# Loads moved ahead of their stages in parts, and both attentions' products reordered, in a two-layer graph transformer

**Profile.** The page is one execution under the profiler, slowest core; times in us unless marked ns, Lnnn a source line. Parts: engine busy times, 40 slices in busy tenths (PEclk is TensorE's granted clock), DMA queues, the critical chain, the costliest instruction groups (busy, mean ns, idle before and its releaser), DMA issues. The chain is left out here.

```text
span 4132.4 us, 40676 instructions
## 1 busy us (share of the span) xinstructions
PE 3419.3 (83%) x12665; PEld 1915.8 (46%) x12666; DVE 2336.9 (57%) x3369; ACT 1329.5 (32%) x2843; POOL 2030.4 (49%) x1879
## 2 busy tenths in 40 slices
PE   6888886999945899649378599999999983899994
PEld 6875432343313454345365244444444443345552
DVE  8762275889877677630221488888888853001111
ACT  0121003444420000121121177777777752100000
POOL 2767765666643777747577444444444412000002
PEclk9998998999977999859698799999999996899997
DMA  2001027777766877535311333333333314232322
GB/s 83 3 6 40 3 46 176 199 206 203 208 150 154 229 216 213 142 118 177 104 10 10 76 93 94 94 95 92 91 91 92 93 43 162 103 129 105 139 85 82
DMA packets 240721, 460.24 MB, mean 111 GB/s; under 512 B 103561, under 2 KB 114145, under 8 KB 240320
## 3 DMA queue, kind: packets, MB, share of 16 engines
q0 software_dynamic: 120000, 305.04, 28.6%
q1 hardware_dynamic: 120575, 153.32, 11.6%
HBM read 408.84 MB, written 48.61 MB: 111 GB/s over the span
## 5 line engine op out<-in xcount | busy, mean ns | idle before, releaser
L2498 PE MATMUL edges_sum_p<-edges_msg,edges_hot 128*125 128x512 f32 x1408 | 618.8, 592 | 1.6 <-DVE all_XT L2363 1.6
L2286 POOL DMA_INDIRECT edges_rows_g<-T,edges_idx x352 | 462.8, 1315 | 152.0 <-issue 82.5
L170 POOL DMA_INDIRECT rec<-sent_recs,sent_place x330 | 403.7, 1223 | 200.2 <-issue 103.2
L170 POOL DMA_INDIRECT rec<-sent_recs,all_place x320 | 386.8, 1209 | 167.5 <-issue 104.4
L1209 POOL DMA_INDIRECT gat_xl<-XL,gat_recs x360 | 347.2, 964 | 200.0 <-issue 106.9
L1531 PE MATMUL sums_sum_p<-gat_xl,sums_hot 128*125 128x512 f32 x720 | 402.7, 652 | 40.5 <-issue 37.6
L2498 PEld LDWEIGHTS edges_sum_p<-edges_msg,edges_hot 128*125 128x125 f32 x1408 | 256.6, 187 | 301.4 <-issue 301.4
L1813 PE MATMUL moe_up_p<-moe_xt,moe_W 128*128 128x512 f32 (+10 forms) x1280 | 394.5, 470 | 1.1 <-ACT moe_xt L1834 1.1
L2485 PE MATMUL edges_w_p<-edges_wf,edges_ht 128*128 128x512 f32 x704 | 320.8, 599 | 3.8 <-ACT edges_w_p L2434 3.8
L2422 ACT ACTIVATE edges_msg<-edges_msg,edges_recs 128x128 f32<-128x128 f32 x1056 | 317.8, 387 | 3.4 <-DVE edges_msg L2352 3.4
L1813 PEld LDWEIGHTS moe_up_p<-moe_xt,moe_W 128*128 128x128 f32 x1280 | 238.2, 191 | 160.5 <-issue 92.5
(11 more groups left out here) (469 smaller groups left out, 6084.9 us busy)
## 6 DMA issues: line engine op xcount, KB each, us to landing
moe_W<-in_L_ffn_W SPq DMA_DIRECT2D x16, 1024.0 KB
moe_W<-in_L_ffn_w_gate SPq DMA_DIRECT2D x8, 2048.0 KB, 7.8
moe_W<-in_L_ffn_w_up SPq DMA_DIRECT2D x8, 2048.0 KB, 12.4
moe_W<-in_L_ffn_w_down SPq DMA_DIRECT2D x8, 2048.0 KB, 18.2
scores_rows_r<-scores_rows SPq DMA_DIRECT2D x15, 750.0 KB
moe_rows<-moe_zeros SPq DMA_DIRECT2D x1, 6400.0 KB, 18.4
gat_xl<-XL,gat_recs POOLq DMA_INDIRECT x360, 3.8
edges_rows_g<-T,edges_idx POOLq DMA_INDIRECT x352, 3.6
```

What stands on the lines that cost most here:

```text
L170: self.nc.gpsimd.indirect_dma_start(out=self.dram[:, :], out_offset=IndirectOffsetOnAxis(ap=self.place[:, j:j + 1], axis=0), in_=self.recs ...
L2286: nc.gpsimd.indirect_dma_start(out=rows_g[:, b, q, :], out_offset=None, in_=table[:, :], in_offset=IndirectOffsetOnAxis(ap=idx[:, b, q:q + ...
L2498: last = nc.tensor.matmul(sum_p[0:TR, part * 512:(part + 1) * 512], hot[:, b, q], msg[:, b, q, F1 + part * 512:F1 + (part + 1) * 512], sta ...
```

**Starting point.**

| stretch, us | stage | what it shows |
|---|---|---|
| 310 to 529 | first attention | 142 record sends |
| 530 to 623 | node table, layer 0 | VectorE's last operation ends at 623.25 |
| 623 to 1196 | edge scores | VectorE 50 to 56 busy of each 60 us |
| 1196 to 1276 | edge weights | VectorE alone |
| 1276 to 1799 | edge sums | TensorE 51 to 60 busy of each 60 us, GpSimd 45 |
| 1799 to 1980 | first mixture | GpSimd 47 busy of 60 us (1860 to 1920) |
| 1980 to 2035 | collecting, table T1 | 10 gathers and 16 record sends |
| 2035 to 2323 | second attention | 186 record sends |
| 2323 to 2362 | convolution, setup | loads, clears, norms |
| 2362 to 3350 | convolution, edges | TensorE 60 busy of each 60 us |
| 3480 to 4132 | second mixture | TensorE 59.7 busy of each 60 us |

**Task.**

```python
# layer 0, graph operator: attention over the edges into a node
m = leaky_relu(x_l[src] + x_r[dst], 0.2)
alpha = einsum('ehc,hc->eh', m, att)
w = exp(alpha - segment_max(alpha, dst)[dst]); w = w / segment_sum(w, dst)[dst]
out = elu(segment_sum(w[:, :, None] * x_l[src], dst) + bias) + x
# layer 0, attention: phi = elu + 1
KV, K_sum = einsum('bhnd,bhne->bhde', k_phi, v), k_phi.sum(axis=2)
y = (q_phi @ KV / (q_phi . K_sum)) @ W_out + b_out
# layer 0, mixture: the best of 8 experts, relu, with biases b1 and b2
# layer 1, graph operator: h = softplus(f_ij @ Wf1 + bf1) - log 2;  W = (h @ Wf2 + bf2) * rcut
#   messages of x[src], Y1 * r_ij / |r_ij| and W, summed by node, then two small products
# layer 1, attention: phi(v) = exp(-|v|^2 / 2) * exp(min(v @ omega, 50)), the same sums, no bias
# layer 1, mixture: the best 2 of 8 experts, silu(g) * u
```

**Patch.**

- The second attention's four weight matrices are loaded by ScalarE's queue while the first mixture's last experts run, into tiles that live through both stages. The convolution's filter weights, its zeroed sums and its constants are made within the second attention, and the vectors' lengths are applied to the records within the edge sums.
- In both attentions TensorE issues the next tile's product between a product and the one that needs its copy.
- In `edge_scores` the records come in three parts; GpSimd waits for `added` and for ScalarE's copy of the linear part in place of `scored`; the residual is added in one operation; the scores are loaded back by parts in the order of nodes while scoring goes on. The bf16 rows of `XR` are 512 wide and no longer 520.
- `edge_weights` finds the maximum within a partition by a scan forward and one back over its result, takes the exponential before the carries are known, and multiplies by a factor.
- The first mixture's second bias is added by VectorE in place of a product of one row. Sends of layer 1 by stage: 36, 14, 88, 24 and 158, before 26, 8, 84, 16 and 186. One `clear_semaphores` is added ahead of the node table.

```diff
+class MixWeights:
+    def __init__(self, s, wq, wk, wv, wo):
+        self.W = [s.sb(n, [P, KC, D]) for n in ("Wq", "Wk", "Wv", "Wo")]
+        self.rows = [wq, wk, wv, wo]
+        self.loaded = s.pool_dma_sem("mix_weights")
+        self.n_loads = 16 * 4 * KC
+    def load(self, eng):
+        for W, rows in zip(self.W, self.rows):
+            for c, r in enumerate(rows):
+                eng.dma_start(W[:, c], r).then_inc(self.loaded, 16)
...
+    def load(self, sp):
+        Wf1, bf1, Wf2, bf2 = self.args
+        sp.wait_ge(self.wf1_zero, 1)
+        for q in range(Q):
+            first = q * REC1 + REC1 - F_RBF
+            sp.dma_start(self.wf1[first:first + F_RBF, q], Wf1).then_inc(self.loaded, 16)
+        sp.dma_start(self.wf2_in[:], Wf2[:, 0:4 * F1]).then_inc(self.loaded, 16)
+        sp.dma_start(self.bf1_c[:], bf1.rearrange("(p o) -> p o", o=1)).then_inc(self.loaded, 16)
+        sp.dma_start(self.bf2_in[:], bf2[0:4 * F1].unsqueeze(0).broadcast_to([P, 4 * F1])).then_inc(self.loaded, 16)
+    def clear(self, nc):
+        nc.vector.memset(self.wf1[:], 0.0).then_inc(self.wf1_zero, 1)
+        nc.vector.memset(self.zeros[:], 0.0).then_inc(self.laid, 1)
+        nc.vector.memset(self.half[:], 0.5).then_inc(self.laid, 1)
+    def lay(self, nc, dve):
+        dve.wait_ge(self.loaded, self.n_loads)
+        for slot, off in ((0, 2 * F1), (1, 0), (2, 1), (3, 2 * F1 + 1)):
+            pick = slice(off, off - off % 2 + 2 * F1, 2)
+            nc.vector.tensor_copy(self.wf2[:, slot], self.wf2_in[:, pick]).then_inc(self.laid, 1)
+            nc.vector.tensor_copy(self.bf2_r[:, slot * F1:(slot + 1) * F1], self.bf2_in[:, pick]).then_inc(self.laid, 1)
+    def clear_sums(self, nc, t):
+        for part in self.agg:
+            nc.vector.memset(part[:, t:t + 2], 0.0).then_inc(self.laid, 1)
...
+                queries(0)
+                for n in range(n_q):
+                    if n + 1 < n_q:
+                        queries(n + 1)
+                    if L1:
+                        query_features(n)
+                pe.wait_ge(q_kept if L1 else q_phi, n_q)
+                keys(0)
+                pe.wait_ge(q_phi, n_q)
+                values(0)
+                for t in range(NT):
+                    if L1:
+                        key_features(t)
+                    if t + 1 < NT:
+                        keys(t + 1)
+                    keys_by_values(t)
+                    if t + 1 < NT:
+                        values(t + 1)
                 pe.wait_ge(kv_ready, 1)
+                for t in range(NT + 2):
                     if t < NT:
+                        attend(t)
+                    if 1 <= t <= NT:
+                        turn(t - 1)
+                    if t >= 2:
+                        project(t - 2)
...
-                    o.link(nc.vector.tensor_tensor(y[:], row[:, 0:D], att[:], ALU.mult))
-                    o.link(nc.vector.tensor_reduce(row[:, D:W], heads(y[:]), AX.X, ALU.add))
...
-                    o.mark(nc.vector.tensor_tensor(m.X[:, t], m.X[:, t], m.XN[:, t], ALU.add))
...
+    def load_recs(self, sp, rec_dram):
+        sp.dma_start(self.recs, rec_dram.rearrange("(p l) w -> p l w", p=P)).then_inc(self.recs_in, 16)
+    def load(self, sp, alpha_dram, k):
+        lo, hi = (0 if j < 0 else self.PARTS[j] * GROUP // self.L for j in (k - 1, k))
+        sp.dma_start(self.a[lo:hi], alpha_dram.rearrange("(p l) h -> p l h", p=P)[lo:hi]).then_inc(self.a_in, 16)
+    def mark(self, nc, dve):
+        L, node = self.L, self.recs[:, :, 2]
+        o = Order(dve, self.marked)
+        dve.wait_ge(self.recs_in, 16)
+        o.mark(nc.vector.memset(self.cut[:, 0:1], -BIG))
+        o.mark(nc.vector.memset(self.cut[:, L:L + 1], -BIG))
+        o.mark(nc.vector.tensor_scalar(self.in_first, node, self.recs[:, 0, 2:3], None, ALU.is_equal))
+        o.mark(nc.vector.tensor_scalar(self.in_last, node, self.recs[:, L - 1, 2:3], None, ALU.is_equal))
+        o.link(nc.vector.tensor_tensor(self.cut[:, 1:L], node[:, 1:L], node[:, 0:L - 1], ALU.is_equal))
+        o.link(nc.vector.tensor_scalar(self.cut[:, 1:L], self.cut[:, 1:L], BIG, -BIG, ALU.mult, ALU.add))
+        o.mark(nc.vector.tensor_scalar(self.single, self.in_first[:, L - 1:L], BIG, -BIG, ALU.mult, ALU.add))
+        o.link(nc.vector.tensor_tensor(self.in_last, self.in_last, self.in_first, ALU.is_gt))
...
-                sp.dma_start(recs[:], rec_dram.rearrange("(g p q) w -> p g (q w)", p=P, q=Q)).then_inc(loaded, 16)
-                sp.dma_start(att_r[:], att_w.rearrange("h c -> (h c)").unsqueeze(0)).then_inc(loaded, 16)
-                sp.wait_ge(rows_kept, 1)
-                sp.dma_start(rows_dram.rearrange("(j k p) -> k j p", j=NSETS, k=KB), rows_t[:]).then_inc(rows_stored, 16)
-                sp.wait_ge(rows_stored, 16)
+                by_group = rec_dram.rearrange("(g p q) w -> p g (q w)", p=P, q=Q)
+                sp.dma_start(att_r[:], att_w.rearrange("h c -> (h c)").unsqueeze(0)).then_inc(att_in, 16)
+                sp.dma_start(recs[:, 0:GS], by_group[:, 0:GS]).then_inc(loaded[0], 16)
+                def store_rows(j):
+                    sp.wait_ge(rows_kept, j + 1)
+                    sp.dma_start(rows_dram.rearrange("(j k p) -> j k p", j=NSETS, k=KB)[j], rows_t[:, j]).then_inc(rows_stored, 16)
+                    sp.wait_ge(rows_stored, 16 * (j + 1))
+                store_rows(0)
...
-                        pool.wait_ge(scored, n - NB + 1)
+                        pool.wait_ge(added, n - NB + 1)
+                        pool.wait_ge(linear_kept, n - NB + 1)
...
+                nc.vector.tensor_tensor(m.X[:], m.X[:], m.XN[:], ALU.add).then_inc(residual, 1)
+                row_numbers(1)
+                row_numbers(2)
...
+                    nc.scalar.copy(linear[:, n % NZ], xl[n % NB][:, :, D:W]).then_inc(linear_kept, 1)
...
+                dve.wait_ge(by_node.a_in, 16 * len(by_node.PARTS))
                 for h in range(H):
-                    o.mark(nc.vector.tensor_tensor_scan(mx[:, :, h], cut_f[:], a[:, :, h], -BIG, ALU.add, ALU.max))
+                    o.mark(nc.vector.tensor_tensor_scan(mx[:, :, h], cut[:, 0:L], a[:, :, h], -BIG, ALU.add, ALU.max))
                 o.settle()
                 o.mark(nc.vector.tensor_copy(ends[:, 0], mx[:, L - 1]))
                 for h in range(H):
-                    o.link(nc.vector.tensor_tensor_scan(bw[:, ::-1], cut_b[:, ::-1], a[:, ::-1, h], -BIG, ALU.add, ALU.max))
-                    o.mark(nc.vector.tensor_copy(ends[:, 1, h:h + 1], bw[:, 0:1]))
-                    o.link(nc.vector.tensor_tensor(mx[:, :, h], mx[:, :, h], bw[:], ALU.max))
-                o.mark(nc.vector.tensor_copy(ends[:, 2], node[:, 0:1].broadcast_to([P, H])))
-                o.mark(nc.vector.tensor_copy(ends[:, 3], node[:, L - 1:L].broadcast_to([P, H])))
+                    o.mark(nc.vector.tensor_tensor_scan(fac[:, h, ::-1], cut[:, L:0:-1], mx[:, ::-1, h], -BIG, ALU.add, ALU.max))
                 o.settle()
-                nc.vector.memset(bw[:, 0:1], 0.0).then_inc(ends_made, 1)
+                nc.vector.tensor_copy(ends[:, 1], fac[:, :, 0]).then_inc(ends_made, 1)
+                nc.vector.tensor_tensor(a, a, fac[:].rearrange("p h l -> p l h"), ALU.subtract).then_inc(shifted, 1)
...
-                    for h in range(H):
-                        o.mark(nc.vector.scalar_tensor_tensor(out=mx[:, :, h], in0=pen[:], scalar=carried[:, k, h:h + 1],
-                                                              in1=mx[:, :, h], op0=ALU.add, op1=ALU.max))
-                    o.settle()
-                nc.vector.tensor_tensor(a[:], a[:], mx[:], ALU.subtract).then_inc(shifted, 1)
+                nc.vector.tensor_tensor(lower[:, 0], ends[:, 1], lower[:, 0], ALU.subtract).then_inc(lowered, 1)
+                nc.vector.tensor_tensor(lower[:, 1], ends[:, 0], lower[:, 1], ALU.subtract).then_inc(lowered, 1)
+                dve.wait_ge(expd, 2)
+                nc.vector.tensor_scalar(share[:], lower[:], -1.0, None, ALU.add).then_inc(share_made, 1)
+                dve.wait_ge(share_made, 1)
+                for h in range(H):
+                    dve.wait_ge(first_made, h + 1)
+                    o.mark(nc.vector.scalar_tensor_tensor(out=fac[:, h], in0=by_node.in_last, scalar=share[:, 1, h:h + 1],
+                                                          in1=fac[:, h], op0=ALU.mult, op1=ALU.add))
+                o.settle()
+                nc.vector.tensor_tensor(a, a, fac[:].rearrange("p h l -> p l h"), ALU.mult).then_inc(weighed, 1)
...
+                    if n == 66:
+                        lengths()
+                    if n == 70:
+                        scales()
...
-                                                  stop=(f == FC - 1 and b2 is None))
-                        if b2 is not None:
-                            mm = nc.tensor.matmul(out, m.ones[0:1, 0:w], b2_r[b][:], start=False, stop=True)
...
+                    if coming is not None and r == n_exp - 2:
```

(102 more changed lines are left out.)

429 lines of the change are left out of this document (259 added, 170 removed).

**After the run.** Faster: a run takes 3.7% less time than it did.

The changed kernel takes 3993.01 us (median of four runs, 3986.59 to 3997.27), the kernel before 4146.9 us on the same chip: a ratio of 0.9625, with a 95% interval of 0.9601 to 0.9649, so about 154 us less. The profiled execution has a span of 3993.0 us and a mean granted TensorE clock of 0.922 (before 0.919). The two profiled spans differ by 139.4 us, less than the medians, because the profiled execution before (4134.23 us) was faster than all four that the median is taken from (4141.47 to 4157.05).

The account below looks back on a forecast made before the run. The prediction took no single engine to bound the kernel: stages follow one another, each with its own limit. Its terms, 7+48+27+28+38+8+5-5-2 = 154 us gained, gave 3996 us, range 3960 to 4040.

Parts of the forecast that it names:

- Ahead of the convolution: Convolution's setup: eight groups loaded first and the rest prepared elsewhere shorten a 27.7 us load wait, clears and norms; 27 us.
- The edge scores' steady part: Edge scores: buffers come free one group earlier, against 40.5 us of VectorE waits for products held up by late gathers; 30 us.
- The start of the edge scores: Edge scores, at the stage's start: 8 us more gained, beside the 30 us for earlier buffers.
- The second attention: Second attention: weights prefetched, copy waits gone, 158 sends instead of 186; GpSimd's floor ends at 2271, TensorE just before; 48 us.
- The first mixture and the table: First mixture: 5 us gained, lost again as six more sends (9 us) delay its rows; table T1 forecast 0.
- the dropped bias products: First mixture: it loses bias products, but 88 sends (131 us) then bind; 5 us gained.
- The edge weights: Edge weights: 18.0 us reload wait mostly ahead, two passes of 6.28 us become one, eight maxima go; 28 us.
- The first attention with the node table: First attention to VectorE's last in the node table: 13 us gained, of which reordering at most 7 us.
- The node table: Node table: three operations of 0.69 us a tile go, until TensorE binds; 8 us.
- The added clearing of semaphores: An extra clearing of semaphores costs 2 us.
- The strongest way to the other side: Edge scores: ScalarE's new in-order copy holds each of 90 groups 2 us (180 us), about 4176 us; slower by over 0.5%: 0.02.

**Why the prediction was right in its total and wrong in several terms.**

The forecast was 3996 us with a range of 3960 to 4040 us; 3993.01 us were measured. The main cause of the gain is shorter waits in three places. In the edge scores (-56.3 us between the two traces) GpSimd gets its gather buffers back one group earlier, and late gathers no longer stop VectorE. In the second attention (-42.7 us) TensorE's new order of products and 28 record sends fewer each shorten one of the two chains that end it. Ahead of the convolution (-26.4 us) less is loaded and cleared. The first two are shown by runs that put them back; the third is read from the trace. The total came out closer than its terms: gains in the scores were taken too low, those in the edge weights and the second attention too high, and two stages forecast as level lost 13 us together. The closeness to the median is therefore partly chance.

**The edge scores' steady part was mis-sized: 30 us forecast, 45 us measured.** The mechanism was named, and it is shown. With GpSimd's earlier wait alone added to the kernel before, the kernel took 4085.07 us against 4145.21 us (ratio 0.9863 [0.983, 0.9896]), and the stretch from first add to last score fell from 533.2 to 486.1 us. With the old wait put back into the changed kernel, that stretch rose from 487.9 to 556.7 us and the kernel took 61 us more (4053.81 us); why it rose above the 533.2 us of the kernel before stays open. VectorE's own work is 5.35 us a group, 481 us for 90 groups, and some 45 us of waits for products lay on top of it; freeing a buffer one group earlier removed nearly all of it and not two thirds. The 22 long intervals between groups in the trace before come nearly all in ones or twos every six groups, at the rhythm of the 750 KB broadcast of hot rows that shares the DMA engines with the gathers. That this broadcast is what delays them is read from the rhythm; it wasn't tried. The Trainium skill, in "DMA: Bandwidth & Descriptors" under "Issuing engines are not separate DMA queues", says that transfers of all issuing engines interleave on the same 16 DMA engines; the trace agrees as far as that rhythm goes.

**The start of the edge scores: 8 us forecast, 11 us measured.** From the node table's end to the first add it took 39.7 us before and 28.7 us after, with the records loaded in parts and the residual's addition moved into this wait.

**The second attention: 48 us forecast, 42.7 us measured, by the mechanism named.** GpSimd's record sends were expected to end it once the product order was new, with TensorE ending just before. They do: the last send ended at 2204.7 us and TensorE's last product at 2187.8, 17 us earlier. The term was mis-sized in what stands around the sends: 158 sends at 1.49 us are 235 us and would have gained some 52, of which the forecast held back 4, but the way to the first send, pauses between sends (7.3 us) and the next stage's start took 10.3. The stage ends with the later of two chains, counted here from its first operation. Before, the computation ended after 288.1 us and the sends after 283.2; after the change they end after 227.1 and 243.3. With the sends' shares put back they end after 226.7 and 283.1, the stage takes 287.8 us, just as before (288.4), and the kernel 4017.44 us. With the old order of products on both engines they end after 271.2 and 241.3, the stage takes 271.5 us and the kernel 4020.5 us. The 16.9 us that this stage still gains on the old one come for the most part from the weights loaded ahead: TensorE's first product comes 4.2 us after the stage's first operation and not 17.8. The forecast counted that load as a gain too, and next to the new order and the new shares it is worth nothing: with the load put back into the stage the kernel took 3991.57 us.

**The first mixture and the table: level forecast, +8.4 and +4.5 us measured.** The step that failed was the cost of the sends moved into them. For the mixture 5 us were counted as gained in the experts' part, and lost again by six more sends in the routing (9 us, of which the sum took 5); for eight more sends at the table nothing was counted. In the traces the routing, up to the first send of the experts' part, grew by 6.1 us. From there to the next stage it took 145.3 us and not 143.0: GpSimd's sends ran from 1757.1 to 1894.9 us, 138 us where 131 were counted, with two pauses of 5.3 and 2.2 us whose cause the trace does not name. With the old shares the mixture took 175.8 us and not 189.8, so the ten moved sends cost 14.0 us there, nearly their full price of 1.49 us each, and eight cost 6.2 us at the table. The remaining 5.6 us (181.4 before against 175.8) are the gain of all other changes in the mixture; the dropped bias products were the only one that was to gain, but no run takes them alone. Of the 42 us that the shares take out of the second attention, 20 are paid in these two stages; only the ten sends that went into the edge sums cost nothing (525.9 us against 526.8 with the old shares).

**The edge weights: 28 us forecast, 16.2 us measured.** The forecast counted the wait for the scores and records that are loaded back, one of two passes of 6.28 us less and eight maxima less. The step that failed was to count nothing for what the new form adds. From the last score to the first scan it took 21.4 us before, 18.0 of them waiting, and 9.2 us after, with two waits of 4.0 and 1.7 us. From there to the finished weights it took 47.9 us and then 36.0: the multiplication by the factor is a new pass over all 2880 values, and it and the subtraction read the factors transposed and take 5.70 us each, where the one pass of before took 3.16. The transposed reading, 1.98 ns a value and not 1.10, is the likely reason; GpSimd beside it is not, since the residual's addition ran at 1.07 ns a value (5120 in 5.48 us) while it too held a gather up. And the way from the finished weights to the first operation of the sums grew from 6.5 to 14.4 us. The timelines of SyncE and GpSimd show where, the kernel before and then after:

```profile
1265.51 0.32 SPq L1248 DMA_DIRECT2D weight<-weights_a  x1
1270.82 6.02 SPq L1375 DMA_DIRECT2D sums_wts<-weight  x3
```

```profile
1172.28 0.35 SPq L1452 DMA_DIRECT2D weight<-all_XN  x1
1180.88 0.95 POOL L1417 DMA_INDIRECT gat_xl<-XL,gat_recs  x1 [0.30 <-issue]
1185.52 6.26 SPq L1591 DMA_DIRECT2D sums_wts<-weight  x3
```

The store of the weights landed 4.8 us after its issue before and 5.7 us after the change, so it hardly became slower. But the stage ends with all engines, and GpSimd issued the last of its 20 gathers ahead at 1180.88 us, where before it was done at 1239.9, 26 us ahead of the store. In all six kernels with the new edge weights the next stage starts 3.7 to 3.9 us after the last gather, while the time from the store to that start varies from 12.0 to 13.2. So by the traces it is GpSimd's gathers that end this stage now; no run moved them.

**The rest.** Ahead of the convolution 26.4 us were gained (27 forecast): GpSimd awaits its records for 6.0 us there and not 27.7, and VectorE's clears stand elsewhere. This is read from the trace, as no run put it back. The first attention with the node table gained 12.9 us (13 forecast). In the attention the sends became the end, as said: the computation ended 17.8 us sooner, but the next stage's first product came only 5.4 us sooner. The node table gained 7.4 us (8 forecast). The added clearing of semaphores was counted at 2 us; where the computation still ended the attention, the next stage started 0.8 us after it with the clearing and 0.3 us without. The strongest way to the other side, ScalarE's added copy holding every score group, did not happen: after the change VectorE waited for a product only 6.1 us in the stage.

**What to carry to other kernels.**

When two engines end a stage within a few microseconds of each other, changing one brings at most those few microseconds: move both limits, and count the gain up to the one that then ends last. Background work that is spread over stages (here the record sends) is a budget; moving a piece is free only where the target stage has slack, and elsewhere each share is to be priced at its full rate. Work issued ahead for the next stage counts as well: where a stage ends with all engines, the engine that issues it can end the stage. A buffer freed one step earlier costs one small copy and can take an irregular stall away entirely, where the engine that bounds the stage has no slack to absorb it.

**What the runs showed of the hardware that was not expected.**

A long VectorE operation with two operands in SBUF held up GpSimd's issue of a gather until it ended. GpSimd's timeline in the edge weights of the kernel after, the gathers that meet the two passes of 5.70 us:

```profile
1149.60 6.38 POOL L1417 DMA_INDIRECT gat_xl<-XL,gat_recs  x1 [0.30 <-issue]
1156.29 0.94 POOL L1417 DMA_INDIRECT gat_xl<-XL,gat_recs  x1 [0.30 <-issue]
...
1166.67 6.40 POOL L1417 DMA_INDIRECT gat_xl<-XL,gat_recs  x1 [0.30 <-issue]
1173.38 0.95 POOL L1417 DMA_INDIRECT gat_xl<-XL,gat_recs  x1 [0.30 <-issue]
```

A gather takes 0.94 us to issue, and 6.38 and 6.40 us where it was issued 0.1 us after a pass had begun (at 1149.46 and 1166.55 us); it ended 0.8 us after the pass. A third meeting, with the residual's single addition of 5.48 us at the start of the edge scores, made a gather of 6.28 us. The same meetings stand in all six kernels with this change. In five of them a gather had begun 0.7 us ahead of the first pass: it took 1.3 us, and the one behind it 5.6. Eight operations of 0.57 us each, also with two operands in SBUF (1161.95 to 1166.52 us), left the gathers beside them at 0.94 to 1.26 us. Together the two passes push the gathers back by 10.9 us, and without that, by an estimate from these rows, the last of them would have been issued at 1170 us, before the weights were stored: seven of the 20 stand behind the store, from 1173.4 us on, and they end the stage. The Trainium skill, in "SBUF — State Buffer" under "Who interferes with whom", says that a VectorE instruction with two SBUF inputs contends with a GpSimd instruction that reads SBUF. The three gathers, whose row numbers lie in SBUF, agree.

ScalarE's place of a copy mattered more than expected. With TensorE's old order of products in both attentions put back alone the kernel took 4056.68 us, and 4020.5 us with ScalarE's copy of the values behind the exponential again: an engine that works in order turns one early wait for the values, 9.3 us a tile, into a delay of all that depends on what stands behind it.

ScalarE took 9 us (1845.83 to 1854.81) to issue the 16 loads of the second attention's weights within the first mixture, and TensorE then waited 4.5 us for an expert's weights, a wait that is absent when those loads stand in the attention's own stage. The sends hid both: the mixture took 189.8 us with them and 189.4 without.
